# Attention scores with the set-apart k as weights and maxima two groups ahead, in a fused attention and mixture-of-experts kernel

## The chip, the cores and the metric

One Trainium2 chip, all 8 cores, each with two of the 16 batch rows (sequences of 512). No core talks to another. The metric is device time in microseconds, that of the slowest core.

## The reference

`x` is (16, 512, 128) in float32. With `xn` the layer norm of `x`, the result is `x + attention(xn) + ffn(xn)`.

```python
q, k, v = (xn @ Wq.T + bq), (xn @ Wk.T + bk), (xn @ Wv.T + bv)      # 16 heads of 8
scores = einsum('bhqd,bhkd->bhqk', q, k) / sqrt(8) + slope[h] * (pos_k - pos_q)
scores = where(causal, scores, -inf)
attention = (softmax(scores) @ v) @ Wo.T + bo
...
# ffn: 32 experts, gate = sigmoid(xn @ gate_w.T); two of four expert groups are kept (by their
# two best scores + bias), then the eight best experts, weights normalised and times 2.5
ffn = sum_e w[t, e] * (silu(xn @ Wg[e].T) * (xn @ Wu[e].T)) @ Wd[e].T + shared_expert(xn)
```

## The kernel before

A core handles two batches (B = 2) of 512 tokens. Each engine has its queue written out by hand, and semaphores join them. Two stages follow each other.

**The FFN stage.** Experts are taken in pairs, 17 units a batch (16 pairs and the shared expert), 34 in all. For unit k TensorE makes gate and up products (`project_unit`), three float32r passes each, for the weights are split into a rounded part (ScalarE, `round_w`) and a rest (GpSimd, `split_w`), and x likewise. ScalarE applies silu (`gate`), VectorE multiplies (`hide`), GpSimd weighs with the routing weight (`weigh`), and TensorE sums all units of a batch into one bank (`down`, float32). The up product of unit k waits until unit k - 2 is hidden. Routing (`pieces`, small VectorE operations on (128, 16) to (128, 128) tiles), layer norm of batch 1, projections of k, q and values, and the first head group's maxima stand beside units, at numbers written in tables (`ROUTING_AT`, `NORMALISE_AT`, `QK_AT`, `MAXIMA_AT`). The routing weights go to DRAM, and come back spread over partitions in chunks of two units, in a ring of four chunks, on SP's queue. Weighing and downs begin after unit 15; downs trail weighing by three units.

**The attention stage.** Heads are taken in groups of four, 8 groups (n = 0 to 7; four for each batch). k and q of a group lie as rows in `kq_rows`: high and low parts by heads, rows for the maxima, rows for the position term, and eight rows that mask roughly. To keep four heads apart in one product, an operand is multiplied with a mask of each head's rows ("set apart"). For group n:
- `maxima(n, r)`, five rounds of two blocks: q as weights against the set-apart k (four instructions of 128x512 on GpSimd), 14 products with the diagonal masks; VectorE reduces each pair of banks (`maximum`), merges and splits (`split_maxima`).
- `turn_maxima(n)` transposes; ScalarE copies them into q's rows (`move_maxima`); then q is set apart (`q_set_apart`: two heads on VectorE, one on ScalarE, one on GpSimd).
- `scores(n, p)`, 10 blocks: k as weights, the set-apart q moving, 512 columns each (four heads times 128 queries), alternating between two banks; ScalarE applies Exp to each.
- GpSimd clears the diagonals (`clear_diagonal`), TensorE multiplies with the values (`multiply(n, kb)`, float32, four heads side by side); sums are moved by ScalarE, transposed (`turn_sums`) and divided on VectorE.

The loop over n mixes the rest of group n + 1's maxima and the first two rounds of group n + 2's between the scores of n, in two pairs of banks of `quad`. In the last group TensorE adds the diagonal masks itself, and the end is done in halves (`half_turn_sums` and so on). After group 4 the heads of batch 0 are turned and projected.

## Time and profile before

| | |
|---|---|
| median of 3 runs | 198.06 us (196.32 to 198.45) |
| profiled execution, its own time | 196.72 us |
| its span, slowest core | 195.0 us (cores: 192.7 to 195.0) |
| TensorE busy | 176.7 us, 91% |
| VectorE, ScalarE, GpSimd busy | 128.7, 103.5, 111.6 us |
| granted clock of TensorE, by core | 0.973 to 0.998 |

The span is from the first to the last instruction of the slowest core; the execution's own time has 1.7 us more around it. TensorE's busy time overlaps itself, for a product's row shows its whole passage: the distance between the starts of two rows is what one costs in a stream.

### The profile page before, as it was taken

What the parts mean: (1) busy time and instruction counts of PE and PEld (TensorE: products, weight loads), DVE (VectorE), ACT (ScalarE), POOL (GpSimd) and SP (SyncE); (2) the same over time, 40 slices, a digit from 0 to 9 for tenths busy, and PEclk for the clock granted to TensorE, in tenths of its full rate; (3) what the DMA queues carried; (4) which work ended last, traced back from release to release, by engine and by line L of the source; (5) the groups of instructions that cost most, each with busy time, mean ns of one, the idle gap of its engine ahead of it and who ended that gap; (6) DMA issues with size and microseconds to landing.
All of it is one profiled execution on the core that took longest, in us unless ns stands there. A gap on an engine that the chain in (4) does not pass through costs nothing.

```text
span 195.0 us, 2726 instructions; the slowest of 8 cores (192.7 to 195.0 us)
## 1 busy us (share of the span) xinstructions
PE 176.7 (91%) x872; PEld 107.8 (55%) x872; DVE 128.7 (66%) x263; ACT 103.5 (53%) x203; POOL 111.6 (57%) x117
## 2 busy tenths in 40 slices
PE   5795878997999979999999999999998999998993
PEld 2274545864775646666666554646464557462442
DVE  1439999998533385354585299798888887885202
ACT  2385434563123241312355358787877876877860
POOL 3649411028942999972556717869695949534200
PEclk9998799999999999999999999999999999999999
DMA  4899500079989257992000003031301201000001
GB/s 116 213 300 219 169 2 0 30 208 235 235 201 241 69 174 197 211 219 62 0 0 3 0 0 73 10 63 21 74 6 37 49 0 54 5 0 0 0 3 54
DMA packets 11750, 17.32 MB, mean 89 GB/s; under 512 B 1976, under 2 KB 5432, under 8 KB 11576
## 3 DMA queue, kind: packets, MB, share of 16 engines
q1 hardware_dynamic: 11688, 16.63, 34.5%
q0 software_dynamic: 48, 0.52, 1.2%
q8 instruction: 7, 0.11, 0.2%
q14 instruction: 7, 0.06, 0.1%
HBM read 13.35 MB, written 0.66 MB: 72 GB/s over the span
## 4 chain that ended last, share of the span: by engine, by line
PE 63%; DVE 19%; ACT 7%; issue 4%; DMA 3%; SPq 2%; DVEq 0%; ACTq 0%
PE sums_ps L1006 14%; PE score_pair L1056 10%; DVE gate_up L763 7%; PE sums_ps L1083 6%; PE quad L1035 5%; PE quad L939 5%; PE quad L941 5%; PE quad L940 5%; ACT kq_rows L485 3%; DMA raw<-in_wu 3%; PE quad L1024 3%; PE misc_ps L935 2%; ACT hidden L562 2%; DVE hidden L741 2%; PE score_pair L1035 1%
## 5 line engine op out<-in xcount | busy, mean ns | idle before, releaser
L562 ACT ACTIVATE hidden<-score_pair 128x512 f32<-128x512 f32 x76 | 43.7, 597 | 18.8 <-PE score_pair L1056 16.6
L384 POOL TENSOR_TENSOR hidden<-hidden,raw 128x512 f32<-128x512 f32 x32 | 40.9, 1304 | 13.1 <-DVE hidden L741 10.6
L471 ACT ACTIVATE hidden<-quad 128x512 f32<-128x512 f32 x34 | 20.4, 600 | 50.5 <-PE quad L941 50.4
L741 DVE TENSOR_TENSOR hidden<-quad,hidden 128x512 f32<-128x512 f32 x34 | 23.3, 689 | 27.2 <-PE quad L941 23.9
L939 PE MATMUL quad<-xt_hi,gate_up 128*128 128x512 f32 x66 | 34.4, 521 | 6.0 <-DVE hidden L741 6.0
L786 DVE TENSOR_REDUCE parts<-quad 128x4 f32<-128x1024 f32 x28 | 33.9, 1222 | 8.0 <-PE quad L1035 7.7
L410 POOL TENSOR_TENSOR gate_up<-kq_rows,const 128x512 fp32r<-128x512 f32 x31 | 33.5, 1097 | 3.2 <-ACT kq_rows L485 3.2
L1056 PE MATMUL score_pair<-gate_up,kq_rows 120*128 120x512 f32 (+1 forms) x76 | 31.9, 452 | 3.0 <-DVE gate_up L763 2.7
L1006 PE MATMUL sums_ps<-hidden,wd 128*128 128x512 f32 x68 | 32.8, 592 | 0.0
L434 POOL TENSOR_SCALAR_AFFINE_SELECT hidden<-hidden 128x512 f32<-128x512 f32 x28 | 17.8, 634 | 21.7 <-ACT hidden L562 21.7
L941 PE MATMUL quad<-xt_lo,gate_up 128*128 128x512 f32 x66 | 26.6, 403 | 0.0
L940 PE MATMUL quad<-xt_hi,gate_up 128*128 128x512 f32 x66 | 26.5, 402 | 0.0
L1035 PE MATMUL quad<-gate_up,kq_rows 120*128 120x512 f32 x70 | 23.9, 409 | 0.1
L1056 PEld LDWEIGHTS score_pair<-gate_up,kq_rows 120*128 120x128 f32 (+1 forms) x76 | 13.9, 190 | 16.4 <-ACT hidden L562 6.8
L1083 PE MATMUL sums_ps<-hidden,values 128*32 128x256 f32 (+3 forms) x240 | 21.4, 437 | 0.4 <-ACT hidden L562 0.4
L763 DVE TENSOR_SCALAR gate_up<-kq_rows,const 128x512 fp32r<-128x512 f32 x22 | 19.5, 927 | 2.9 <-ACT kq_rows L485 2.5
L939 PEld LDWEIGHTS quad<-xt_hi,gate_up 128*128 128x128 f32 x66 | 12.7, 193 | 15.5 <-DVE hidden L741 9.3
L1006 PEld LDWEIGHTS sums_ps<-hidden,wd 128*128 128x128 f32 x68 | 12.6, 189 | 7.5 <-issue 4.9
L940 PEld LDWEIGHTS quad<-xt_hi,gate_up 128*128 128x128 f32 x66 | 12.8, 194 | 5.8 <-issue 4.1
L1035 PEld LDWEIGHTS quad<-gate_up,kq_rows 120*128 120x128 f32 x70 | 13.2, 190 | 3.3 <-issue 1.0
L374 POOL TENSOR_TENSOR gate_up<-raw,gate_up 128x512 fp32r<-128x512 f32 (+2 forms) x10 | 10.9, 1114 | 6.4 <-ACT gate_up L450 6.4
L941 PEld LDWEIGHTS quad<-xt_lo,gate_up 128*128 128x128 f32 x66 | 12.7, 192 | 3.0
(138 smaller groups left out, 200.7 us busy)
## 6 DMA issues: line engine op xcount, KB each, us to landing
raw<-wt_rows SPq DMA_DIRECT2D x32, 256.0 KB, 5.0
kq_rows<-kq_split SPq DMA_DIRECT2D x24, 128.0 KB, 3.1
wd<-in_wd SPq DMA_DIRECT2D x1, 1088.0 KB, 12.9
raw<-in_wg SPq DMA_DIRECT2D x3, 256.0 KB, 6.7
raw<-in_wu SPq DMA_DIRECT2D x3, 256.0 KB, 7.9
x_rows<-in_x SPq DMA_DIRECT2D x2, 256.0 KB, 4.8
kq_rows<-in_fixed POOLq DMA_DIRECT2D x1, 512.0 KB, 10.8
out<-result SPq DMA_DIRECT2D x1, 256.0 KB, 2.3
```

The costliest lines, as they stand in the source:

```text
L384: pool.tensor_tensor(slot, slot, spread[:, c % SPREAD_RING, r % CHUNK, :], ALU.mult).then_inc(weighted, 1)
L410: pool.tensor_tensor(out[n % 2][:, j, :], rows[n % GROUPS].bitcast(F32), mask, ALU.mult).then_inc(done, 1)
L562: act.activation(weights[:, kb, :, qb * P:(qb + 1) * P], bank("score", n, p).rearrange("p (j q) -> p j q", j=PER), ACT.Exp).then_inc(score ...
L763: V.tensor_scalar(out[n % 2][:, j, :], rows[n % GROUPS].bitcast(F32), const[:, own + j:own + j + 1], None, ALU.mult).then_inc(done, 1)
L786: V.tensor_reduce(out[:, (4, 5, 3, None, 2)[r], :], ps.rearrange("p i (j k) -> p j i k", j=PER), AX.XY, ALU.max, negate=True).then_inc(don ...
L939: pe.matmul(out, lhs[0], rhs[0], start=True, stop=False)
L940: pe.matmul(out, lhs[1], rhs[0], start=False, stop=False)
L941: return pe.matmul(out, lhs[0], rhs[1], start=False, stop=True)
L1006: pe.matmul(ffn_ps[:, :], wd[:, tile(u)], hidden[:, k % HIDDEN_RING, :], start=u == 0, stop=u == UNITS - 1).then_inc(summed, 1)
L1035: last = pe.matmul(out.rearrange("p (j k) -> p j k", j=PER), q_rows[g][0:ROWS, tile(qb)], k_apart[n % 2][0:ROWS, :, tile(kb)], start=True, ...
L1056: last = pe.matmul(out.rearrange("p (j q) -> p j q", j=PER), k_rows[n % GROUPS][rows, tile(kb)], q_apart[n % 2][rows, :, tile(qb)], start= ...
L1083: last = pe.matmul(out[32 * j:32 * j + 32, (first - start) * P:(end - start) * P], values[:, b, at:at + 32], weights[:, kb, j, first * P:e ...
```

## The change

**Scores.** q is no longer set apart. The set-apart k, whose mask now lets each head's rows of maxima and the masking rows through too, becomes the weights, and plain q rows move: for k block t and each of four heads one product of 512 - 128 t columns, 16 instead of 10. They fill pairs of banks, two heads a pair: (block 0), (blocks 1 and 3 together), (block 2), each twice, so six score uses and six exponentials a group, of 2 x 512, 2 x 512 and 2 x 256 columns. The order of the multiplication is blocks 0, 1, 3, 2, and block 2's stands in the next group's stretch.

**Banks.** Three pairs (two of `quad`, one of `score_pair`) rotate over scores and maxima; each use waits for the reader of the pair's last use.

**A group ahead.** While group n's scores run, the maxima of n + 2 are made; those of groups 0 and 1 stand beside units 23 to 33. `split_maxima` goes to GpSimd from group 1 on. `kq_rows` holds all eight groups, so k and q of batch 1 are filled in at unit 21 (12 DMAs of 128 KB on SP), and the fixed rows are fetched once for each batch (two DMAs of 512 KB on GpSimd's queue). Weights of the exponentials have two buffers. In the last group the diagonals are cleared on GpSimd as in the others.

**FFN stage.** The first routing stands at units 0, 4, 4, 4, 5, 5, 5, 6, 6, 7, 8, 9, instead of 0, 0, 1, 1, 3, 3, 4, 5, 6, 6, 7, 8. k and q: ScalarE rounds straight from PSUM, VectorE makes the rest (`split_kq`; was ScalarE twice and GpSimd). No scores and no Exp stand between the last downs. `weigh` waits for unit 14 at least.

```diff
-SCORES = [(kb, qb) for kb in range(TILES) for qb in range(kb, TILES)]
+SEGMENT = [0, 512, 1024, 896]
+MULTIPLY = [0, 1, 3, 2]
+SCORES = [(0, 0), (0, 1), (1, 0), (1, 1), (2, 0), (2, 1)]
...
-        SPLIT_ATTENTION_AT, QK_AT, VALUES_AT, ROWS_AT = 10, ((12, 13), (19, 21)), (17, 18), (12, 13, 15, 18)
-        K_APART_AT, MAXIMA_AT, MAX_TURN_AT, Q_APART_AT = ((21, 22, 22, 22), (25, 29, 33, 31)), (23, 24, 25, 27, 28), 30, (31, 31, 30, 31)
-        MAXIMA_BEFORE, SCORES_BEFORE, EXPONENTIALS_BEFORE = (1, 2), (1, 4), (2, 2)
-        NORMALISE_AT = (8, 9, 11)
-        ROUTING_AT = ((0, 0, 1, 1, 3, 3, 4, 5, 6, 6, 7, 8), (12, 12, 12, 12, 12, 12, 12, 13, 13, 17, 19, 20))
         BESIDE = [(10, ("kq", 0, 0)), (12, ("kq", 0, 1)), (16, ("values", 0)), (18, ("kq", 1, 0)), (20, ("kq", 1, 1)), (21, ("values", 1))]
         BESIDE += [(k, ("max", 0, i)) for i, k in enumerate((23, 24, 25, 26, 27))]
         BESIDE += [(k, ("max", 1, i)) for i, k in enumerate((29, 30, 31, 32, 33))]
         TURN_AT = 29
         ROWS_AT = (13, 21)
         K_APART_AT = (20, 21, 21, 22)
         NORMALISE_AT = (7, 8, 11)
         ROUTING_AT = ((0, 4, 4, 4, 5, 5, 5, 6, 6, 7, 8, 9), (12, 12, 12, 12, 12, 12, 12, 13, 13, 16, 17, 19))
...
         slots = []
         for n in range(NG - 1):
             for i in range(NS):
                 slots.append(("score", n, i))
                 if n + 2 < NG and i < NM:
                     slots.append(("max", n + 2, i))
         USES += [(i % 3, use) for i, use in enumerate(slots)]
         USES += [((2, 1)[i % 2], ("score", NG - 1, i)) for i in range(NS)]
...
             def scores(n, i):
                 kb, h = SCORES[i]
                 out = take_pair("score", n, i)
                 if i == 0:
                     pe.wait_ge(misc_free, MISC_FREE["max", n])
                 blocks = [(kb, 0)] + ([(3, 3 * P)] if kb == 1 else [])
                 for block, (t, at) in enumerate(blocks):
                     for j in range(2):
                         last = pe.matmul(out[:, j, at:at + S - t * P], k_apart[n % 4][:, 2 * h + j, tile(t)], q_rows[n][:, t * P:], start=block == 0, stop=(t, at) == blocks[-1])
```

The queues for group n from 1 to 5 are then. TensorE: scores 0, maxima 0, scores 1, multiply(n - 1, 2), maxima 1, turn_maxima(n + 1), scores 2, maxima 2, scores 3, turn_sums(n - 1), multiply(n, 0), maxima 3, scores 4, multiply(n, 1), maxima 4, scores 5, multiply(n, 3), where maxima are those of n + 2. VectorE: maximum 0, 1, 2, divide(n - 1), maximum 3, 4, merge. ScalarE: exponentials 0, 1, move_sums(n - 1), move_maxima(n + 1), exponentials 2 to 5. GpSimd: k of group n + 3 set apart for head 0, clear 0, head 1, clear 1, clear 3, heads 2 and 3, clear 2, split_maxima(n + 2).

## Rows read from the trace of the kernel before

**Rows 1.** Busy time by stretch of core 0: window, length, engines, clock, DMA
```profile
20.00:40.00 20.00, 17.09 (x75) 12.32 (x74) 18.79 (x71) 8.75 (x19) 3.56 (x3) 0.96 0.17 52
...
130.00:140.00 10.00, 9.52 (x61) 5.38 (x61) 8.49 (x14) 7.80 (x17) 7.79 (x9) 1.00 0.19 40
```

**Rows 2.** The chain of waits at the end of a group: start, us, what
```profile
128.15 0.27 ACT kq_rows L485
...
128.44 1.68 DVE gate_up L763 x2
...
130.16 0.50 PE score_pair L1056
```

**Rows 3.** The timeline of TensorE in one group: start, duration, line, output, count, idle
```profile
120.57 0.63 PE L1035 MATMUL quad<-gate_up,kq_rows 120*128 120x512 f32 x2
121.03 0.40 PE L1056 MATMUL score_pair<-gate_up,kq_rows 120*128 120x512 f32 x1
...
121.72 0.50 PE L1056 MATMUL score_pair<-gate_up,kq_rows 120*128 120x512 f32 x1
122.06 0.40 PE L1035 MATMUL quad<-gate_up,kq_rows 120*128 120x512 f32 x1
...
128.30 1.42 PE L1083 MATMUL sums_ps<-hidden,values 128*32 128x384 f32 x16
130.16 0.50 PE L1056 MATMUL score_pair<-gate_up,kq_rows 128*128 128x512 f32 x1 [0.44 <-DVE gate_up L763]
```

**Rows 4.** Instruction groups by shape, VectorE, ScalarE, GpSimd: busy us, mean ns
```profile
L786 DVE TENSOR_REDUCE parts<-quad 128x4 f32<-128x1024 f32 x28 | 33.9, 1222 | 8.0 <-PE quad L1035 7.7 <-PE quad L1024 0.3
...
L562 ACT ACTIVATE hidden<-score_pair 128x512 f32<-128x512 f32 x76 | 43.7, 597 | 18.8 <-PE score_pair L1056 16.6 <-PE score_pair L1024 1.2
L577 ACT COPY sums_t<-sums_ps 128x512 f32<-128x512 f32 x7 | 4.1, 583 | 0.0
L562 ACT ACT_TABLE_LOAD x1 | 1.3, 1283 | 0.6 <-PE score_pair L1056 0.6
L584 ACT COPY sums_t<-quad 128x256 f32<-128x256 f32 x1 | 0.4, 372 | 0.5 <-PE quad L1083 0.5
...
L410 POOL TENSOR_TENSOR gate_up<-kq_rows,const 128x512 fp32r<-128x512 f32 x31 | 33.5, 1097 | 3.2 <-ACT kq_rows L485 3.2
L434 POOL TENSOR_SCALAR_AFFINE_SELECT hidden<-hidden 128x512 f32<-128x512 f32 x28 | 17.8, 634 | 21.7 <-ACT hidden L562 21.7
```

**Rows 5.** The chain of waits: 128-column products and transposes of TensorE in succession
```profile
50.09 0.89 PE score_pair L1019 x8
...
124.31 0.44 PE misc_ps L935 x4
```

**Rows 6.** The chain of waits: last downs, first score and last sums of group 7
```profile
109.90 1.72 PE sums_ps L1006 x4
...
181.09 0.50 PE score_pair L1056
...
189.24 0.38 ACT sums_t L584
```

**Rows 7.** The timelines of VectorE and TensorE at the first maxima
```profile
69.58 3.59 DVE L763 TENSOR_SCALAR gate_up<-kq_rows,const 128x512 fp32r<-128x512 f32 x3
...
73.43 0.71 PE L1035 MATMUL score_pair<-gate_up,kq_rows 120*128 120x512 f32 x2 [1.37 <-DVE gate_up L763]
```

**Rows 8.** The timeline of VectorE in the routing, and the landing of expert weights
```profile
14.90 1.32 DVE L673 TENSOR_TENSOR hi<-choice 128x64 f32<-128x64 f32 x1
...
28.06 0.69 DVE L741 TENSOR_TENSOR hidden<-quad,hidden 128x512 f32<-128x512 f32 x1
...
39.38 0.22 DVE L673 TENSOR_TENSOR hi<-choice 128x64 f32<-128x64 f32 x1
...
44.24 0.69 DVE L741 TENSOR_TENSOR hidden<-quad,hidden 128x512 f32<-128x512 f32 x1
...
DMA to landing us min/median/max: 4.0/6.3/11.6
```

More of the change, by code:

```diff
@@ L524, in _ @@
                 gate(k)
-                for b in range(B):
-                    for w in range(2):
-                        if k == QK_AT[b][w] + 1:
-                            round_qk(2 * b + w)
+                for at, use in BESIDE:
+                    if k == at and use[0] == "kq":
+                        round_kq(*use[1:])
                 if k == XT1:
@@ L788, in split_maxima @@
             def split_maxima(n):
[L789 to L795 removed]
                 dve.wait_ge(max_merged, n + 1)
[L797 to L799 removed]
+                dve.wait_ge(zeroed, 2)
```

557 lines of the change are left out of this document (254 added, 303 removed).

## The prediction

> **What bounds the kernel now.** Read the busy time by stretch first [rows 1]. In the groups TensorE is busy 9.5 of 10 us at the full clock; between 14 and 47 us it waits, and there VectorE is the full engine (18.79 of 20 us). So the span is the sum of TensorE's work from 47 us on, its waits, and a VectorE-bound start. Then read the chain of waits over one head group [rows 2]. The groups start at 120.23, 130.16, 140.12 and 150.17, 9.95 apart, and each ends in one loop: the maxima are turned, ScalarE copies them into the q rows, VectorE sets two heads apart (1.68 us), and the first score product starts at once. The timeline of TensorE's rows [rows 3] shows how little that costs: the multiplication begun at 128.30 runs 1.42 us, the next score starts at 130.16, so 0.44 us is idle. The other 9.4 is work: 14 products for maxima and 10 for scores at 0.23 each (120.57 to 121.03 holds two), 5.5 together; multiplications 0.36 + 1.00 + 1.42 = 2.8; the transposes 0.45; and about 0.1 more at each of five places where a float32r product follows float32 work (121.72 to 122.06 is 0.34 for one product).
>
> **A group in the steady part (n = 1 to 5).** The change takes q's four setting-apart instructions away and turns the maxima two groups ahead, so the loop of [rows 2] no longer closes and its 0.44 is gone. What is late next? Three PSUM pairs now serve scores and maxima alternately in eleven uses, and each use waits for the reader of the use three before. I laid the order of the new queue out with these durations. A maximum takes 1.22 [rows 4]. An exponential over 1024 columns isn't there; copies from PSUM take 0.372 for 256 columns and 0.583 for 512, so 512 more columns are 0.42 and such an exponential is 0.597 + 0.42 = 1.0 (six a group, 4.9 in all, for ten at 0.545, 5.5). The 10 score products become 16: four of 512, four of 384, four of 256, four of 128 columns, 5120 as before. At 0.23 per 512 they would cost 0.18 for 384 and 0.13 to 0.15 for 256. A float32r product of 128 columns isn't in the trace. From below it is bounded by a transpose of the same shape, 0.11 (four in 0.44), from above by the 512-column product, 0.23; beside it stands the value projection, whose 128-column products take 0.22 each (0.89 for four, each two instructions) [rows 5]. I take 0.22, the nearest real product. Scores are then 0.94 + 0.72 + 0.6 + 0.88 = 3.1 for 2.35 (2.6 at the low end).
> The Trainium skill's "TensorE: Matmul & The Clock Gate", section Back-to-back issue gap, gives about 81 ns per product at 128 columns for streams with weight loads; by it these four would cost 0.3, not 0.88, and the sum below would be some 3 us lower over the groups. No row here has that case.
> Now the walk, times from a group's first score: score 0 to 0.57; the next use (maxima 0) needs the pair that the last maxima of the group before used: its reduction starts 0.2 after its product and takes 1.22, while only 0.25 + 0.36 + 0.57 of other work lies between, so it starts at 0.86; score 1 to 1.8, multiplication of block 2 to 2.35, maxima 1 (three products) to 3.15, score 2 to 4.1, maxima 2 to 4.55; score 3 waits for the reduction of maxima 1 and ends at 5.4; transposes to 5.9; multiplication 0 to 6.9 (its mask was ready at 3.6); maxima 3 to 7.9; score 4 to 8.2; multiplication 1 to 9.0; maxima 4 to 9.8; score 5 and multiplication 3 to 10.5. So 10.5 against 9.95: 0.3 of waits on reductions, as large as what was removed, and 0.75 more products. VectorE (6.6 of 10.5), ScalarE (6.6) and GpSimd (four 1.04 and four 0.63, 7.2 with two small splits) do not bound it. With the low price it is 10.2. Group 4 carries heads and projection, 1.5 us of work, of which 0.3 fills the wait: 11.7 against 11.0. Five groups: 53.7 for 50.9, **+2.8** (+1.3 to +3.5; -2.5 if no wait and no break were left).
>
> **Start of attention.** Before, four scores and two rounds of maxima of group 1 lie between the last downs, and the table load of Exp (1.28 us) with them, hidden. After, all of group 1's maxima stand beside the last units: nine more products before the end of the downs (+2.1), four scores fewer (-0.9), two breaks fewer (-0.3): **+0.9**. Group 0 then starts from nothing: score 0 ends at 0.57, Exp's table loads in the open, its exponential ends at 3.05, and maxima 1 of group 2 needs that pair, 1.5 us of wait. The same walk ends at 11.15. Before, from the end of the downs (111.62) to 120.23, it is 8.6 [rows 6]: **+2.5**. The table's cover is gone; that is its price. The skill's "ScalarE: Activation LUTs", What ACT_TABLE_LOAD costs, puts 1.38 us of drain on top of 1283 ns; the row [rows 4] shows the 1283 ns alone; with the drain group 0 would be 1.4 longer.
>
> **The last two groups.** Group 6 has no maxima to make: ScalarE sets it. Exponentials 0 and 1 end at 2.6, sums and maxima are moved by 4.2, exponential 3 ends at 6.15, GpSimd's clearing (0.63 [rows 4]) at 6.8, multiplication 1 at 7.65, the rest at 8.35: **-1.6** on 9.94. In group 7 the masks on TensorE go, and GpSimd clears its four diagonals, with two pairs instead of four banks. Exponential 1 ends at 3.3 (its score stands behind multiplication 2 of group 6), sums moved 3.85, exponentials 2 and 3 at 4.85 and 6.3, clearing 7.0, multiplication 1 7.9, score 5, its exponential 8.9, clearing 9.55, the last multiplication 10.4. Before it is from 181.09 to 189.24, where the sums are copied [rows 6], 8.15: **+2.2**. What follows is unchanged.
>
> **FFN stage.** At 69.58 three settings-apart of k stand in a row on VectorE (3.59 us, GpSimd weighing beside them) and TensorE's first maxima wait until 73.43, 1.37 idle [rows 7]. After, they are spread over units 20 to 22, so the first maxima after unit 23 find them done: **-1.5**. Maxima of group 1 need a hide (0.61) and a reduction (1.22) per step of 2.3 to 3 us: hidden.
> The DMAs are moved too: fixed rows are fetched twice on GpSimd's queue (0.5 MB more at 9 us, while weights land), and twelve transfers of k and q for batch 1, at about 0.6 each, go through SP at unit 21 ahead of the spread of chunk 9 and later. The ring is three steps ahead (some 9 us), the queue is late by 7 plus 5 of landing; weighing then waits about 4 us, and the downs trail it by three units, so I price it at nothing, with 3 us if that cover is too short.
>
> **Start, 14 to 47 us.** While GpSimd splits weights, VectorE's operations on SBUF take as long as GpSimd's: 1.32 for what takes 0.22 alone [rows 8]; the six such rows of the first routing lose about 5.8 us, the one of the second 1.1. The skill's "SBUF — State Buffer", Who interferes with whom, says that a VectorE instruction with two SBUF inputs blocks against a GpSimd one that reads SBUF: by that rule, which the rows bear out, hides (one PSUM input, 0.69 throughout) and reductions are free.
> After, unit 4 is hidden at 18.3, but then eleven routing operations stand there, ScalarE waits for the last weight chunk (the latest landing was 11.6 us after its issue [rows 8], and the last chunk is issued at 7.4 to 9.2), so GpSimd splits it at 21 to 23.5, against the next pieces: hide 5 at 22.1, hide 6 at 25.4 (before 28.06 [rows 8]). From there the same pieces, plus two splits of k and q now on VectorE (1.3) and a wait of 1.4 for q's rounding at unit 12: hide 12 at 36.2, hide 13 at 43.35 (44.24 [rows 8]). **-1.0**, between -3 (chunk early, no waits) and +1 (chunk late behind the second fetch).
>
> **The sum.** 195.0 - 1.0 - 1.5 + 0.9 + 2.5 + 2.8 - 1.6 + 2.2 = 199.3, 4.3 more. The profiled execution took 196.72 for a span of 195.0, so 201.0. It lies 1.3 below the median of 198.06 and near the lowest, 196.32; I keep 201.0.
>
> **Rivals.** (1) *The pairs never wait and the start gains its 3 us.* For: TensorE's floor without waits and breaks is near 9.4, and ten exponentials become six. Against: the reductions of 1.22 stand in the slots. Groups -2.5 instead of +2.8, start -3, the openings as above: 195.0 - 3 - 1.5 + 0.9 + 2.2 - 2.5 - 1.6 + 2.0 = 191.5, time 193 to 195. Chance 0.22. (2) *Narrow products are cheap.* 0.11 for 128 columns, group 10.0 to 10.2, less wait in the last group: about +1.5, time 198. For it the transposes, against it the value products. Chance 0.24. (3) *SP's twelve transfers decide.* Weighing starves once its lag passes three units: +3 on my sum, 204. Chance 0.08. (4) *It does not remove the loop.* If the maxima of the next group were still turned last, it would show as TensorE waiting for the copy of maxima before each first score; the order of the queues rules it out save for a late GpSimd split (0.8 us of slack): in my range. My forecast keeps 0.46.
> About 1% is what a measurement can tell from no change. Forecast and (3) are slower; (2) mostly within; (1) faster: 0.22 faster, 0.26 within, 0.52 slower. The range reaches from the edge of (1) to beyond the forecast with part of (3): 194.0 to 204.5.
>
> **What would show it.** Groups 10.2 to 10.6 apart, idle before maxima 0 and score 3 with VectorE's reduction as releaser; Exp's table load after the last down with 1.5 us idle on TensorE; last sums copied 10.4 after the last group's first score; no wait at the first maxima. It is wrong if 128-column products start 0.11 apart, if groups are under 9.9, or if unit 16 starts more than 2 us earlier than now.

## The result, and the profile after

| | before | after |
|---|---|---|
| median of 4 runs | 197.19 us | 211.78 us (210.53 to 212.14) |
| ratio | | 1.071, interval 1.062 to 1.079 |
| span of the slowest core, profiled execution | 195.0 | 208.8 (core 1), for a time of 210.53 |

The changed kernel is 7% slower. The prediction said 201.0 us, between 194.0 and 204.5: the sign was right, the size far off. In some executions of every version the cores of one die or of both show a lower granted clock and the time is some per cent longer; ratios leave those executions out, and none is given where too few others are left.

First the page, busy time of the slowest core and the clock row (40 slices of 5.2 us; a digit is the granted clock in tenths of the full one, 9 for 90% or more):

```profile
PE 183.7 (88%) x916; PEld 115.2 (55%) x916; DVE 117.6 (56%) x235; ACT 93.7 (45%) x161; POOL 103.3 (49%) x125
...
PEclk9999969997899999999999999999999999999965
```

The clock has three dips: the sixth slice (26 to 31 us, right behind the long wait at the start), slices 10 and 11 (47 to 57 us), and the last two. None was in the sum. The first costs nothing that the marks show: from hide 6 to hide 12 it is 12.0 us on all eight cores, five with this dip and three without. The busy time by stretch answers to [rows 1], core 1:

```profile
20.00:40.00 20.00, 12.69 (x46) 8.27 (x45) 14.70 (x64) 8.15 (x17) 3.54 (x3) 0.91 0.32 70
130.00:140.00 10.00, 9.76 (x63) 5.84 (x66) 6.38 (x9) 6.15 (x12) 6.35 (x11) 1.00 0.01 2
...
22.00:24.00 2.00, 0.00 (x0) 0.00 (x0) 0.00 (x0) 0.32 (x1) 0.00 (x0) 1.00 0.89 183
...
50.00:52.00 2.00, 2.00 (x6) 1.20 (x5) 1.24 (x2) 0.60 (x1) 1.28 (x2) 0.50 0.99 266
...
200.00:204.00 4.00, 3.44 (x24) 1.65 (x25) 0.86 (x4) 0.74 (x2) 0.33 (x1) 0.52 0.00 0
```

Between 20 and 40 us VectorE was the full engine before (18.79 of 20) and now has 14.70: the stage waits for something else. From 22 to 24 us no engine works but ScalarE at the very end (0.32), and only the DMA engines are busy (0.89). In a head group TensorE works 9.76 of 10 us, more than the 9.52 of before, and a group still got longer. Half clock (0.50, 0.52) stands at 50 to 52 us and in the last 8 us.

Where the 13.8 us of span came from, by marks of the slowest cores (core 0 before, core 1 after), beside the terms of the prediction:

| stretch | predicted | measured |
|---|---|---|
| start, to TensorE's unit 15 | -1.0 | +3.83 (48.82 for 44.99) |
| unit 15 to the first down, without the moved projection of the values (0.89) | 0 | +1.24 |
| from there to the end of the downs, values put back | -0.6 (-1.5 and +0.9) | -0.4 |
| group 0 | +2.5 | +2.4 |
| groups 1 to 5 | +2.8 | +3.6 |
| group 6 | -1.6 | -0.9 |
| group 7 and the end | +2.2 | +4.0 |
| sum | +4.3 | +13.8 |

Six of the nine and a half microseconds missed are in the first two lines. The start, VectorE's timeline on core 1:

```profile
18.16 0.69 DVE L714 TENSOR_TENSOR hidden<-quad,hidden 128x512 f32<-128x512 f32 x1 [0.83 <-ACT hidden L468]
18.77 0.97 DVE L646 TENSOR_TENSOR hi<-choice 128x64 f32<-128x64 f32 x1
...
21.15 0.18 DVE L660 TENSOR_TENSOR group_score<-hi,lo 128x16 f32<-128x16 f32 x1
25.44 0.69 DVE L714 TENSOR_TENSOR hidden<-quad,hidden 128x512 f32<-128x512 f32 x1 [4.12 <-ACT hidden L468]
...
40.71 0.69 DVE L714 TENSOR_TENSOR hidden<-quad,hidden 128x512 f32<-128x512 f32 x1 [1.16 <-PE quad L910]
43.01 0.75 DVE L742 SCALAR_TENSOR_TENSOR kq_split<-score_pair,bq,kq_split 128x512 fp32r<-128x512 f32 x1 [1.61 <-ACT kq_split L499]
```

Hide 4 is at 18.16 as predicted, the routing operations run nearly without GpSimd beside them, and then VectorE waits 4.12 us for ScalarE. ScalarE's timeline and the landing of the expert weights (shortest, median and longest of ten transfers) tell why:

```profile
23.68 0.62 ACT L447 CAST gate_up<-raw 128x512 fp32r<-128x512 f32 x1 [5.62 <-DMA raw<-in_wu]
...
DMA to landing us min/median/max: 3.7/6.3/15.8
```

The last chunk takes 15.8 us from issue to landing (11.6 before [rows 8]). ScalarE's queue has its rounding ahead of the silu of unit 5, so ScalarE, and behind it hide 5, TensorE and GpSimd, stand still for a chunk that unit 13 is the first to need. Then comes the second hole, at unit 12, TensorE's timeline of core 1:

```profile
48.82 0.50 PE L908 MATMUL quad<-xt_hi,gate_up 128*128 128x512 f32 x1 [3.05 <-DVE hidden L714]
...
49.38 0.40 PE L910 MATMUL quad<-xt_lo,gate_up 128*128 128x512 f32 x1
...
51.29 0.63 PE L909 MATMUL quad<-xt_hi,gate_up 128*128 128x512 f32 x1
51.72 0.63 PE L910 MATMUL quad<-xt_lo,gate_up 128*128 128x512 f32 x1
52.14 1.64 PE L986 MATMUL score_pair<-wv,xt_raw 128*128 128x128 f32 x8
```

TensorE is idle for 3.05 us (1.56 before, in the same place). The first products behind that still start 0.23 apart, then 0.43 (51.29 to 51.72): the granted clock has gone from 1.00 to 0.50, 2.4 GHz to 1.2. The split of q and its wait (0.75 and 1.61 us above) and seven steps of batch 1's routing lie between hides 12 and 13, 7.35 us apart where it was 6.34.

The groups, by the chain of waits of core 1 (start, us, what):

```profile
126.84 1.24 DVE parts L758
128.12 0.73 PE quad L994 x2
128.85 0.46 PE quad L1012 x2
...
130.54 0.25 PE score_pair L996
130.81 1.24 DVE parts L758
132.09 0.78 PE score_pair L1012 x4
...
135.70 0.78 PE sums_ps L1037 x8
...
137.41 1.24 DVE parts L758
```

Two reductions of 1.24 us stand in the chain of each of groups 1 to 4, ahead of maxima 0 and of score 3, the two places that the prediction named, and only the second in group 5. The chain repeats after 10.57 us (126.84 to 137.41). Groups 1, 2 and 3 take 10.56 to 10.59, group 5 takes 10.25, and group 4, which also turns and projects the heads of batch 0, 12.52 (11.03 before). Part of the last is a wait of TensorE for ScalarE's copy of the turned heads, for only multiplication 3 (0.43 us) lies between; TensorE's timeline:

```profile
170.71 1.13 PE L1055 MATMUL misc_ps<-wo,heads_t 128*128 128x128 f32 x8 [0.52 <-ACT heads_t L536]
```

The exponential of 1024 columns and the load of its table, groups by shape:

```profile
L549 ACT ACTIVATE hidden<-quad 128x1024 f32<-128x1024 f32 x11 | 11.1, 1024 | 1.4 <-PE quad L1012 1.3
...
L549 ACT ACT_TABLE_LOAD x1 | 1.3, 1283 | 6.5 <-PE quad L1012 6.5
```

1.02 us for the predicted 1.0, and the table load in the open.

### The profile page after: what moved, and what is told of

Its sections match the earlier page's. It is cut to its first block, busy times and chain, and to the rows that moved or that the text cites. A ratio compares the mean times of both kernels' runs of the same rounds, so it can differ in the third digit from the quotient of the medians.

```text
span 208.8 us, 2759 instructions; the slowest of 8 cores (205.1 to 208.8 us)
## 1 busy us (share of the span) xinstructions
PE 183.7 (88%) x916; PEld 115.2 (55%) x916; DVE 117.6 (56%) x235; ACT 93.7 (45%) x161; POOL 103.3 (49%) x125
## 4 chain that ended last, share of the span: by engine, by line
PE 65%; DVE 12%; DMA 8%; ACT 7%; SPq 3%; issue 3%; POOL 1%; ACTq 0%; DVEq 0%
PE sums_ps L975 14%; DMA raw<-in_wu 8%; PE sums_ps L1037 8%; DVE parts L758 6%; PE quad L908 5%; PE quad L910 5%; PE quad L994 5%; PE quad L909 5%; PE score_pair L994 5%; PE quad L1012 5%; ACT hidden L549 3%; PE score_pair L1012 2%; PE misc_ps L904 2%; PE quad L996 2%; PE score_pair L996 2%
## 5 line engine op out<-in xcount | busy, mean ns | idle before, releaser
L383 POOL TENSOR_TENSOR hidden<-hidden,raw 128x512 f32<-128x512 f32 x32 | 40.5, 1295 | 38.2 <-DVE hidden L714 26.5
L758 DVE TENSOR_REDUCE parts<-quad 128x4 f32<-128x1024 f32 x16 | 19.4, 1225 | 12.5 <-PE quad L996 6.4
L416 POOL TENSOR_TENSOR gate_up<-kq_rows,const 128x512 fp32r<-128x512 f32 x24 | 24.6, 1040 | 0.0
L758 DVE TENSOR_REDUCE parts<-score_pair 128x4 f32<-128x1024 f32 x16 | 19.5, 1222 | 3.5 <-PE score_pair L996 2.8
L402 POOL TENSOR_SCALAR_AFFINE_SELECT other_weights<-other_weights 128x512 f32<-128x512 f32 x16 | 10.0, 635 | 22.3 <-ACT other_weights L549 22.3
L1012 PE MATMUL quad<-kq_rows,gate_up 128*128 128x512 f32 (+3 forms) x82 | 19.8, 343 | 0.7 <-DVE parts L758 0.7
L402 POOL TENSOR_SCALAR_AFFINE_SELECT hidden<-hidden 128x512 f32<-128x512 f32 x16 | 10.0, 636 | 17.5 <-ACT hidden L549 17.5
L549 ACT ACTIVATE other_weights<-quad 128x1024 f32<-128x1024 f32 (+1 forms) x15 | 13.1, 883 | 10.5 <-PE quad L1012 10.5
L1012 PEld LDWEIGHTS quad<-kq_rows,gate_up 128*128 128x128 f32 x82 | 13.8, 189 | 7.1 <-DVE parts L758 2.9
L549 ACT ACTIVATE hidden<-quad 128x1024 f32<-128x1024 f32 (+1 forms) x16 | 14.0, 891 | 7.9 <-PE quad L1012 7.9
L975 PEld LDWEIGHTS sums_ps<-hidden,wd 128*128 128x128 f32 x68 | 12.6, 190 | 8.6 <-issue 6.7
L994 PE MATMUL quad<-gate_up,kq_rows 120*128 120x512 f32 x40 | 15.1, 441 | 1.6 <-ACT hidden L549 1.4
## 6 DMA issues: line engine op xcount, KB each, us to landing
kq_rows<-in_fixed POOLq DMA_DIRECT2D x2, 512.0 KB, 13.8
```

What stands on the lines that cost most here:

```text
L383: pool.tensor_tensor(slot, slot, spread[:, c % SPREAD_RING, r % CHUNK, :], ALU.mult).then_inc(weighted, 1)
L416: pool.tensor_tensor(k_apart[n % 4][:, j, :], k_rows[n].bitcast(F32), mask, ALU.mult).then_inc(k_apart_full[n % 4], 1)
L549: act.activation(weights[n % 2][:, 2 * h:2 * h + 2, SEGMENT[kb]:SEGMENT[kb] + width], pair("score", n, i)[:, :, 0:width], ACT.Exp).then_in ...
L758: V.tensor_reduce(out[:, (4, 5, 3, None, 2)[r], :], ps.rearrange("p i (j k) -> p j i k", j=PER), AX.XY, ALU.max, negate=True).then_inc(dve ...
L975: pe.matmul(ffn_ps[:, :], wd[:, tile(u)], hidden[:, k % HIDDEN_RING, :], start=u == 0, stop=u == UNITS - 1).then_inc(summed, 1)
L994: last = pe.matmul(out[:, i, :].rearrange("p (j k) -> p j k", j=PER), q_rows[n][0:ROWS, tile(qb)], k_apart[n % 4][0:ROWS, :, tile(kb)], st ...
```

## The experiments

Times are medians, ratios are to the kernel before. Since the slowest core changes from run to run, the marks below are medians over the eight cores of the profiled execution. "Hole" is TensorE's idle time ahead of unit 15; "to the end" is from unit 15's first product to the end of the downs.

| | hide 5 | hide 12 | 12 to 13 | hole | to the end | end of downs |
|---|---|---|---|---|---|---|
| before | 26.8 | 38.1 | 6.35 | 1.56 | 65.3 | 110.8 |
| after | 25.0 | 40.2 | 7.35 | 3.05 | 67.25 | 115.9 |
| fixed_late | 23.4 | 38.0 | 7.35 | 3.05 | 67.5 | 113.7 |
| round_late | 21.4 | 38.2 | 7.35 | 3.05 | 67.2 | 113.5 |
| before_routing | 24.0 | 39.2 | 6.35 | 1.56 | 65.3 | 112.1 |
| old_start | 26.8 | 39.6 | 7.35 | 3.05 | 68.3 | 115.5 |
| old_fixed | 26.7 | 39.1 | 7.35 | 3.05 | 67.5 | 114.3 |
| split_late | 24.8 | 40.1 | 6.86 | 2.55 | 66.8 | 114.9 |
| filled | 24.9 | 40.2 | 7.35 | filled | 66.1 | 114.4 |
| values_late | 25.3 | 40.6 | 7.36 | 3.05 | 67.15 | 115.65 |
| start_repaired | 22.9 | 39.4 | 6.86 | filled | 66.0 | 113.0 |

Each row is one profiled execution, and the columns differ in how well they repeat. The changed kernel and four variants of below have one and the same start; their medians lie between 39.4 and 40.2 at hide 12 and between 115.2 and 115.9 at the end of the downs. The kernel before and k_early, equal up to unit 20, have 38.1 and 37.3 at hide 12. So a difference of less than 0.8 us between two rows shows nothing in these two columns, nor in that of hide 5, while the medians of "12 to 13" and "hole" repeat to 0.02. The times spread as well: values_late and reordered, whose marks hardly move, have ratios of 1.059 and 1.063 where the changed kernel has 1.071, so the causes are read from the marks and not from a difference of 1% in the time.

### What holds hide 5 back

**fixed_late.** The second fetch of the fixed rows is issued behind the splits.

```diff
-            for b in range(B):
-                pool.dma_start(kq_rows[R_MAX:, b * GROUPS:(b + 1) * GROUPS, :, :], dram["fixed"]).then_inc(fixed_in, 16)
+            pool.dma_start(kq_rows[R_MAX:, 0:GROUPS, :, :], dram["fixed"]).then_inc(fixed_in, 16)
             for c in range(1, len(W_CHUNKS)):
                 split_w(c)
+            pool.dma_start(kq_rows[R_MAX:, GROUPS:NG, :, :], dram["fixed"]).then_inc(fixed_in, 16)
```

> The changed kernel with one edit: the second fetch of the fixed rows (0.5 MB) is issued on GpSimd's queue behind the splitting of the expert weights, not ahead of it. Theory (the second fetch crowds the last weight chunk out; ScalarE waits for it in order, and hide 5 comes at 25.4): the chunk lands 2 to 4 us earlier, hide 13 moves from 48.1 to 44 to 46, and the time falls by 2 to 4 us, to a ratio of 1.05 to 1.06. Rival (the chunk is late because SP's own 3 MB ahead of it saturate the DMA engines, whatever GpSimd adds): under 1 us, ratio 1.07.

Measured: 208.62 us, ratio 1.051 (1.043 to 1.059). Of the ten weight transfers the slowest takes 11.2 to 12.6 us to land by core (13.5 to 16.0 in the changed kernel, 10.4 to 12.5 in the kernel before), hide 12 is back at 38.0, the 38.1 of before, and the end of the downs comes 2.1 us earlier. Theory held: the place of the extra 512 KB costs 2.1 us by itself.

**fixed_both.** Both fetches behind the splits.

```diff
+            for c in range(1, len(W_CHUNKS)):
+                split_w(c)
             for b in range(B):
                 pool.dma_start(kq_rows[R_MAX:, b * GROUPS:(b + 1) * GROUPS, :, :], dram["fixed"]).then_inc(fixed_in, 16)
-            for c in range(1, len(W_CHUNKS)):
-                split_w(c)
```

> The changed kernel with both fetches of the fixed rows behind the splitting of the expert weights. Theory: another 0.5 MB out of the way of the last weight chunk, 4 to 5 us less than the changed kernel in all, ratio 1.045 to 1.05, and ScalarE's wait for the chunk nearly gone. Rival as for the single fetch: no difference.

Measured: 212.24 us (208.80 to 213.47, no ratio), so the time doesn't tell whether the expected gain came. The last landing is 8.0 to 9.1 us after its issue, and ScalarE no longer waits for it on any core. Yet on cores 0 to 3 hide 5 is at 23.2 to 24.6, no earlier than with one fetch moved (23.0 to 25.0). VectorE's timeline of core 0 shows what is next:

```profile
18.08 0.69 DVE L714 TENSOR_TENSOR hidden<-quad,hidden 128x512 f32<-128x512 f32 x1 [0.83 <-ACT hidden L468]
18.69 0.98 DVE L646 TENSOR_TENSOR hi<-choice 128x64 f32<-128x64 f32 x1
19.60 1.31 DVE L647 TENSOR_TENSOR lo<-choice 128x64 f32<-128x64 f32 x1
20.95 1.17 DVE L650 TENSOR_TENSOR hi<-hi 128x32 f32<-128x32 f32 x1
22.04 0.18 DVE L651 TENSOR_TENSOR lo2a<-hi 128x32 f32<-128x32 f32 x1
...
23.38 0.69 DVE L714 TENSOR_TENSOR hidden<-quad,hidden 128x512 f32<-128x512 f32 x1
```

GpSimd splits weights here from 14.40 to 22.07, and three of the routing operations take 0.98, 1.31 and 1.17 us instead of about 0.2. They have two inputs in SBUF; the hides, with one input in PSUM, keep their 0.69, also under the splits. The trace agrees in this with the Trainium skill's "SBUF — State Buffer", Who interferes with whom: a VectorE instruction with two SBUF inputs contends with a GpSimd instruction that reads SBUF.

**round_late.** ScalarE rounds the last chunk behind the silu of unit 6 instead of 4.

```diff
-        ROUND_W_AT, ROUND_ATTENTION_AT = (1, 3, 4), 7
+        ROUND_W_AT, ROUND_ATTENTION_AT = (1, 3, 6), 7
```

> The changed kernel with ScalarE's rounding of the last weight chunk at unit 6 instead of unit 4; the DMAs stay. Theory A (ScalarE's queue, standing at the chunk, is what stops units 5 and 6): gates 5 and 6 run before it, VectorE's routing goes on in that time, 2 to 4 us less. Theory B (the chunk itself is late and unit 6 is reached long before it lands at 23.7): the wait only moves behind gate 6 and at most 2 us is won. Rival C (GpSimd's split then falls on the routing of units 6 to 8, each VectorE operation on SBUF 1.3 instead of 0.3): nothing is won.

Measured: 209.57 us (207.03 to 211.75, no ratio). The chunk lands as late as ever (14.0 to 17.2 us after its issue), ScalarE waits 1.8 instead of 4.8 us for it at the median (2.7 instead of 5.9 on core 4), hide 5 starts 3.5 us earlier, hide 12 is at 38.2, and the end of the downs comes 2.4 us earlier. Theory A is the nearest. Either cure, an earlier landing or a later wait, takes the 2 us of delay of hide 12 away, so this 2.1 us is one loss with two causes: late bytes, and a queue that waits for them too early.

### Whether the packed routing costs or gains

**before_routing.** The kernel before with the new places of the first batch's routing.

```diff
-        NORMALISE_AT = (8, 9, 11)
-        ROUTING_AT = ((0, 0, 1, 1, 3, 3, 4, 5, 6, 6, 7, 8), ...
+        NORMALISE_AT = (7, 8, 11)
+        ROUTING_AT = ((0, 4, 4, 4, 5, 5, 5, 6, 6, 7, 8, 9), ...
```

> The kernel before with one edit: the first routing and the layer norm of batch 1 at the units of the changed kernel (0, 4, 4, 4, 5, 5, 5, 6, 6, 7, 8, 9 and 7, 8, 11). It tells the placement apart from the rest of the start. Theory (the placement alone is harmless, the fetch is not): with one fetch the last chunk lands at 19.6, ScalarE waits 1 to 2 us, and the time is within 1% of before, ratio 0.99 to 1.01. Rival (the placement is the loss: eleven operations ahead of hide 5 and a stand of ScalarE): ratio 1.02 to 1.03. Third, the placement as intended frees VectorE of GpSimd: 0.98.

Measured: 201.43 us, ratio 1.018 (1.010 to 1.025), nearest the rival. At the median of the cores the placement loses 1.1 us at hide 12 and 1.3 at the end of the downs, little more than two executions differ by; the time is 3.2 us longer. The profiled execution shows why the slowest core can lose more: core 2 begins at half clock (8.7 to 19.0 us) and has hide 12 at 43.6, and cores 1 and 6 wait 1.6 us for the first maxima. The timeline of VectorE, core 0:

```profile
20.51 0.98 DVE L673 TENSOR_TENSOR hi<-choice 128x64 f32<-128x64 f32 x1
21.42 1.32 DVE L674 TENSOR_TENSOR lo<-choice 128x64 f32<-128x64 f32 x1
22.78 1.17 DVE L677 TENSOR_TENSOR hi<-hi 128x32 f32<-128x32 f32 x1
...
25.21 0.69 DVE L741 TENSOR_TENSOR hidden<-quad,hidden 128x512 f32<-128x512 f32 x1
```

Hide 5 is 2.8 us earlier than before at the median (24.0 for 26.8), but more operations lie behind it, and hide 12 is at 39.2. Three, not six, of the operations still run under a split. ScalarE waits for the last chunk on six of the eight cores here, up to 2.7 us, and on one, 1.3 us, in the kernel before.

**old_start.** The changed kernel with the old places (the same two lines back).

> The changed kernel with the first batch's normalisation and routing operations back at the units where they stood before; everything else as changed. Theory (the packing of eleven routing operations between hide 4 and hide 5 costs by itself, as it did on the kernel before, +1.2 on the first down): first down, median of the cores, falls from 53.2 to 51.8 to 52.2 us, time about 1.2 below 211.8. Rival (the late last weight chunk sets hide 5 whatever VectorE has to do): hide 5 still starts at 25 or later, first down stays within 0.4 of 53.2.

Measured: 210.36 us, ratio 1.060 (1.052 to 1.068). Hide 12 comes 0.6 earlier, the first down 0.5, the end of the downs 0.4, which is no more than two executions differ by. The expected 1 to 1.4 us at the first down did not come. Hide 5 is at 26.8, where the kernel before has it.

**old_fixed.** Old places and the late fetch together.

> The changed kernel with the old routing places and the second fetch of the fixed rows behind the splitting of the weights. Theory (landing and placement are separate losses that add): the last chunk lands within 12.4 us of its issue, hide 5 starts near 22.5, first down 49.6 to 50.4, of the 5.4 us lost at the start 3.0 to 3.8 come back, and the rest, 1.6 to 2.4, sits behind unit 10: the splits of k and q on VectorE, the wait for q's rounding at unit 12, and TensorE's idle time ahead of unit 16. Rival (they overlap, both only keep hide 5 from starting): first down stays above 50.8, no better than the 51.1 of the fetch alone.

Measured: 210.02 us, ratio 1.061 (1.055 to 1.067). The rival holds: hide 12 at 39.1 is no better than the 38.0 of the late fetch alone, first down 51.7. Hide 5 stays at 26.7: with the old places the late chunk isn't what holds it. With the weights in time the packed places look like the better ones on the changed kernel (by 1.1 us at hide 12, 0.8 against the run repaired below, which has the same start), and like the worse ones on the kernel before. These differences are near the spread of the marks; whether the order really turns, and why, stays open. Landing and placement don't add.

### The hole at unit 12 and the clock behind it

**split_late.** VectorE splits q behind hide 15 instead of hide 12.

```diff
-                    if k == at and use[0] == "kq":
+                    if use[0] == "kq" and k == (15 if use[1:] == (0, 1) else at):
                         split_kq(*use[1:])
```

> The changed kernel with VectorE's split of batch 0's q moved from behind hide 12 to behind hide 15. Theory (that split and its wait for ScalarE's rounding, 0.75 and 1.61 us ahead of the routing operations, hold hide 13 back and leave TensorE idle 3.05 instead of 1.56 us, after which the clock falls): hide 12 to hide 13 takes 5.7 to 6.4 us instead of 7.35, TensorE's idle time ahead of unit 15 falls to 1.0 to 2.0, the half clock behind it is gone on all cores, and the end of the downs comes 2.5 to 3.5 us earlier than 115.9. Rival (the clock has another cause): 1.0 to 1.4 earlier only, unit 15 and 16 still at 0.43 per product on most cores.

Measured: 209.59 us, ratio 1.055 (1.046 to 1.063). The hides are 6.86 apart and the hole is 2.55, not 1.0 to 2.0: both theories' sizes were missed. VectorE's first routing operation now shows the wait:

```profile
39.69 0.69 DVE L714 TENSOR_TENSOR hidden<-quad,hidden 128x512 f32<-128x512 f32 x1 [1.15 <-PE quad L910]
42.15 0.23 DVE L641 TENSOR_SCALAR th<-th 128x128 f32<-128x128 f32 x1 [1.78 <-ACT th L457]
```

and ScalarE's timeline what it is:

```profile
41.27 0.69 ACT L499 ACTIVATE kq_split<-score_pair,bq 128x512 fp32r<-128x512 f32 x1 [1.69 <-PE score_pair L910]
41.85 0.27 ACT L457 ACTIVATE th<-misc_ps 128x128 f32<-128x128 f32 x1
```

ScalarE has q's rounding ahead of the gate scores that the routing needs. Taking q's split off VectorE only moved the wait to the next item of the same queue. Behind the hole of 2.55 us four of eight cores keep the full clock, where one of eight did behind 3.05; to the end it is 66.8 instead of 67.25.

**filled.** Twelve products whose result nothing uses, in the hole.

```diff
+                if k == 15:
+                    for _ in range(12):
+                        pe.matmul(ffn_ps[:, :], wqk_hi[:, 0, :], xt_hi[:, 0, :], start=True, stop=True)
                 project_unit(k)
```

> The changed kernel with twelve products of 512 columns that serve nothing, 2.8 us of work, in TensorE's idle time ahead of unit 15; no result is changed. Theory (the half clock behind that idle time is 2.1 us of the loss by itself): unit 15 starts no later, its products take 0.23 instead of 0.43 each, from its start to the first down 3.6 instead of 5.7 us, end of the downs 1.5 to 2.2 us earlier on the cores that had the half clock. Rival (the clock falls for another reason, or the idle time was cheaper than the filling): the products stay at 0.43 or unit 15 starts later, no gain over 0.3 us.

Measured: 208.99 us, ratio 1.053 (1.044 to 1.063). Theory held: hide 13 is where it was, and on all eight cores the half clock behind the hole is gone. TensorE, core 0:

```profile
47.27 0.50 PE L908 MATMUL quad<-xt_hi,gate_up 128*128 128x512 f32 x1 [0.25 <-DVE hidden L714]
47.60 0.39 PE L909 MATMUL quad<-xt_hi,gate_up 128*128 128x512 f32 x1
...
50.84 1.02 PE L975 MATMUL sums_ps<-hidden,wd 128*128 128x512 f32 x2
```

From unit 15 to the first down 3.57 us; core 0 of the changed kernel needs 5.71 (47.33 to 53.04). To the end it is 66.1 to 66.2 on every core, and 66.1 to 68.5 without the fillers. The clock costs 0 to 2.4 us by core, 1.2 at the median.

**values_late.** The values of batch 0 projected behind unit 17, as before.

```diff
-(16, ("values", 0))
+(17, ("values", 0))
```

> The changed kernel with the value projection of batch 0 behind unit 17, as before, instead of behind unit 16. Theory (from unit 15 on TensorE is never idle, so the place of this work only moves the first down, a mark, and costs nothing): first down 0.9 to 1.7 us earlier, the end of the downs and the time unchanged within 0.4 us. Rival (it delays the downs and all behind them): both marks 0.9 or more earlier, time 0.9 below.

Measured: 210.56 us, ratio 1.059 (1.050 to 1.067). The first down comes 1.1 us earlier (52.1), the end of the downs 0.2 earlier: by the marks a moved mark, as the theory had it. The time is 1.2 us shorter, which the rival asked for, but the intervals of the two ratios overlap and no mark shows where it would come from.

**start_repaired.** All of these together (late fetch, late rounding, late split, fillers, values), and the early table load of below.

> The changed kernel with all single repairs of the start together: second fetch of the fixed rows behind the splits, ScalarE's rounding of the last weight chunk behind the gate of unit 6, q's split behind hide 15, fillers ahead of unit 15, values behind unit 17, and the exponential's table loaded early. Theory (the start explains 5 us, and it is these steps; the table 1.3; the rest is in the groups): end of the downs at 109.8 to 111.3 instead of 115.9 (before 110.8), turn of group 1's maxima 2.59 behind it, time 204 to 206, ratio 1.025 to 1.04, the head groups still 10.6 apart. Rival (the repairs overlap, and another wait holds VectorE at the start): end of the downs above 112.5, ratio above 1.04.

Measured: 205.22 us, ratio 1.034 (1.026 to 1.043). Time as the theory, end of the downs as the rival: 113.0 at the median, 111.0 to 115.6 by core. The cores are of two kinds. On 0, 1, 2 and 6 it is 111.0 to 112.2, on 3, 4, 5 and 7 113.8 to 115.6, and those four begin at half clock; TensorE, core 4, then core 6:

```profile
15.36 0.63 PE L912 MATMUL quad<-xt_lo,gate_up 128*128 128x512 f32 x1
```

```profile
11.64 0.39 PE L912 MATMUL quad<-xt_lo,gate_up 128*128 128x512 f32 x1
```

The granted clock from 12 to 16 us is 0.50 on cores 3, 4, 5 and 7, and 1.00 on the others. The kernel before has such cores too (0.50 on 2, 6 and 7), the changed kernel two with a shorter dip (0.78 and 0.94), so this is no part of the change. In this run the four cores that have it end the downs 3 us later at the median; in the kernel before their marks lie among those of the others. On the cores at full clock from 12 to 16 us, the end of the downs is 111.6 (median of four) for 115.95 (median of six) of the changed kernel and 110.6 (median of four) of the kernel before: 4.4 of 5.3 us are back.

### The groups

**reordered.** Maxima 1 and 4 each one place earlier in TensorE's queue, ahead of a multiplication.

```diff
-                if n:
-                    multiply(n - 1, 2)
                 if n + 2 < NG:
                     maxima(n + 2, 1)
+                if n:
+                    multiply(n - 1, 2)
...
                 scores(n, 4)
-                multiply(n, 1)
                 if n + 2 < NG:
                     maxima(n + 2, 4)
+                multiply(n, 1)
```

> The changed kernel with two places of TensorE's queue changed: maxima 1 ahead of the multiplication of block 2, and maxima 4 ahead of the multiplication of block 1, nothing else. Theory (the groups are 10.6 apart because score 3 and the next group's maxima 0 each wait for a reduction that starts too late, with too little work in between): 0.57 and 0.84 us of work move into the two gaps, both waits vanish, and the groups come 9.9 to 10.1 apart, 2.5 to 3.5 us less in all, ratio 1.053 to 1.058. Rival (TensorE's own work, narrow products and a late weight load at each of eleven uses, is the bound): groups stay above 10.4, under 1 us.

Measured: 210.91 us, ratio 1.063 (1.052 to 1.075); groups 10.5 apart instead of 10.6. The forecast was missed. The chain of waits of core 0:

```profile
128.50 1.04 ACT other_weights L549
129.58 0.74 PE score_pair L994 x2
...
131.37 0.52 PE quad L1012 x4
131.89 0.52 PE quad L994 x2
132.41 0.53 PE score_pair L1012 x4
```

The reductions are gone from the chain, but maxima 1, now earlier, waits for the exponential of score 0 (1.04) in its pair. With three pairs there is a reader in each slot. The rows with x4 are prices without waits: two products of 384 and two of 128 columns take 0.52.

**half_reduce.** The reductions of groups 2 to 7 read only 64 of each 128 columns; half of the candidates for these maxima are left out.

```diff
+                half = slice(0, P if n < 2 else P // 2)
-                    V.tensor_reduce(..., ps.rearrange("p i (j k) -> p j i k", j=PER), AX.XY, ...)
+                    V.tensor_reduce(..., ps.rearrange("p i (j k) -> p j i k", j=PER)[:, :, :, half], AX.XY, ...)
```

> The changed kernel with VectorE's reductions reading only the first 64 of 128 columns of each head's block (maxima of groups 2 to 7 leave the other half out), so each takes about 0.7 us instead of 1.22; TensorE's and ScalarE's work is the same. Theory (reductions set the period): the same gain as reordering the queue, groups 9.9 to 10.1 apart. Rival (TensorE's work is the bound): no change. Third (the exponentials, 1.03 each, are next to wait for): 10.2 to 10.4.

Measured: 207.24 us, ratio 1.046 (1.035 to 1.058). With reductions of 0.69 us groups 1 to 3 are 9.83 apart, and nothing but TensorE's work is left in the chain, core 3:

```profile
131.65 0.52 PE quad L1013 x4
132.17 0.52 PE quad L995 x2
...
141.49 0.52 PE score_pair L1013 x4
```

Theory held: the length of the reductions sets the period, 0.75 us a group. It also gives the floor of the new order, 9.83 against the 9.95 of before: without these waits the change would have gained 0.1 in such a group, while group 4 still takes 11.75 for 11.03.

**early_table.** One exponential of a spare column ahead of the real ones, so that the table is loaded under the last downs.

```diff
+            act.activation(exp_spare[:, :], const[:, C_POW:C_POW + 1], ACT.Exp)
             for n in range(NG - 1):
                 exponentials(n, 0)
```

> The changed kernel with one exponential of a (128, 1) column on ScalarE ahead of the first scores' exponential, so Exp's table is loaded under the last downs. Theory (the open table load costs what the forecast said): 1.3 us less, the first group 9.7 instead of 11.0, ratio 1.064. Rival (score 1 and the reductions would have stopped TensorE in that time anyway): under 0.5 us.

Measured: 209.18 us, ratio 1.056 (1.047 to 1.065). From the end of the downs to the turn of group 1's maxima 2.59 instead of 3.88: 1.29 back, the 1283 ns of the load's row. The Trainium skill's "ScalarE: Activation LUTs", What ACT_TABLE_LOAD costs, would add a drain of 1.38; no run here shows one.

**mask_on_tensor.** The last group's diagonals masked by TensorE again instead of GpSimd (sixteen products of 128 columns, no clearing).

```diff
+                    for block, (t, at) in enumerate(blocks):
+                        for j in range(2):
+                            last = pe.matmul(out[:, j, at:at + P], mask_r[:, :], ident_r[:, :], start=False, stop=(t, at) == blocks[-1])
```

> The changed kernel whose last group's diagonals are masked by TensorE (16 products of 128 columns more) instead of cleared by GpSimd. Theory (the last group is long because exponential, clearing and multiplication stand in line four times): 1 to 1.5 us less at the end. Rival (the order of two pairs and the place of score 1 behind group 6's multiplication set it, and 16 products at 0.11 to 0.13 cost 2 us): nothing or up to 0.5 us worse.

Measured: 212.63 us, ratio 1.073 (1.063 to 1.083); from the last turn to the end 23.7 instead of 23.1. The rival holds: GpSimd's clearing isn't what makes the last group long.

**repaired.** Old places, late fetch, early table.

> The same as the kernel with the old routing places and the late second fetch, and one dummy exponential ahead of the first real one, so that the table is loaded under the last downs. Theory (three losses that add): 1.3 us faster than that kernel, from the end of the downs to the turn of group 1's maxima 2.59 instead of 3.88; against the kernel before still slower, ratio 1.02 to 1.04, as the head groups' 10.6 against 9.95 and the longer last group stay. Rival (the losses of the start and the table overlap): no more than 0.5 us faster than the kernel without the dummy.

Measured: 207.71 us, ratio 1.049 (1.043 to 1.056), 2.3 us under old_fixed, of which the marks show 1.29 up to the turn of group 1's maxima and 0.5 at the end of the downs. The table's gain adds to the start's; the ratio expected was too low.

**k_early.** The kernel before, k of group 0 set apart one unit earlier.

```diff
-        K_APART_AT, ... = ((21, 22, 22, 22), ...
+        K_APART_AT, ... = ((20, 21, 21, 22), ...
```

> The kernel before, with the k of group 0 set apart one unit earlier, at units 20, 21, 21 and 22 instead of 21, 22, 22 and 22. Theory (the three settings-apart in a row hold the hides back, and TensorE's first maxima idle 1.37 us for them): the wait ahead of the first maxima shrinks below 0.5 us, and the downs, which follow the same hides, end 0.7 to 1.5 us earlier; ratio 0.993 to 0.997. Rival (VectorE has to do the same work before unit 23 whatever its order, and TensorE waits elsewhere for the same hides): the wait moves, the end of the downs stays within 0.3 us and the ratio is 1.00.

Measured: 197.76 us (12 runs) for 198.31 (17), ratio 0.998 (0.994 to 1.002): no difference that can be measured. The 1.37 us of [rows 7] turned out to be there on core 0 alone; the other seven cores of the kernel before have no wait for VectorE at the first maxima, and take 65.2 to 65.3 us from unit 15 to the end of the downs where core 0 takes 66.5. In k_early no core has the wait, and all eight take 64.9 to 65.0: 0.3 us of gain that the marks show and the time is too coarse for. No version here beat the kernel before by more than can be measured.

## Why the prediction was wrong, step by step

**Start, 14 to 47 us: the failed step.** It was priced at -1.0, with +1 as its worst. Measured: +5.07 on the slowest cores (+3.83 and +1.24), +3.15 and about +1.1 at the median. By parts, at the median: the late chunk and ScalarE's early wait for it 2.1 (shown by fixed_late and round_late, each by itself), the longer block at unit 12 1.0 (7.35 for 6.35, and split_late moved half of it), and the half clock behind the hole 1.2 (shown by filled). The prediction had seen the chunk, the rounding's place and the second fetch, but its sum took the landing of 11.6 from the kernel before as if 512 KB more on the way cost nothing, and allowed 2 us for them in its range; the landing was 15.8, and the loss of the whole start 6.1 more than the sum had. Its mechanism for GpSimd against VectorE was right and for once harmless: the chunk came so late that the routing was over. The block at unit 12 was forecast at 7.15 and was 7.35; what was not asked is what TensorE's idle time does to its clock, a term that the sum put at nothing. 1.56 us of it left the clock whole on all eight cores before, and 3.05 us halved it on seven of eight.

**The FFN wait, -1.5 and +0.9.** The +0.9 for nine more products, four fewer and the breaks is 66.1 for 65.3 at the median, so +0.8. The -1.5 was a wait of core 0 alone; on the slowest cores it seems to come out, since core 0 was the slowest before, but the other seven had nothing to gain. GpSimd's weighing waited for SP's late transfers up to 6.15 us on core 0 and 8.4 on core 3, more than the 4 of the estimate, and the downs still never waited: rival (3) did not occur.

**Group 0, +2.5.** +2.4. The load in the open and its wait are as predicted (1.29 came back by hiding it).

**Narrow products, 0.22 for 128 columns.** Wrong end. Two products of 384 columns and two of 128 take 0.52 together where the walk had 0.8. With 0.17 for a wide one, an estimate by its columns from the 0.23 of 512, a narrow one costs about 0.1. The 0.11 of the transposes was the nearer row, and the prediction's own sign of being wrong, narrow products 0.11 apart, came. The Trainium skill's "TensorE: Matmul & The Clock Gate", Back-to-back issue gap, has about 81 ns for a product of 128 columns in a stream with weight loads; the trace is nearer to that than to the value projection's 0.22.

**Groups 1 to 5, 10.5 and 11.7.** 10.6 in groups 1 to 3, though the products were cheaper by 0.56 us a group, eight products of 384 and 128 columns taking 1.04 for 1.6: so rival (2) had the price right and its conclusion, 10.0 to 10.2, wrong. That 10.5 and 10.6 agree is in part luck. The walk had 10.2 of work and 0.3 of waits on reductions; half_reduce shows 9.83 of work and puts 0.75 down to the reductions, so two errors cancel. The places of the waits and their releaser were right. The walk left out that the first product behind a wait takes 0.34 instead of 0.23. The 0.8 us by which the five groups missed is group 4's: 12.5 for the walk's 11.7, which let the heads fill a wait where they brought one of 0.52. (The prediction's list of TensorE's work in a group of before adds up to 9.3, not to the 9.4 or 9.5 that the sentence needs; nothing in the sum hangs on it.)

**Group 6, -1.6; group 7, +2.2.** -0.9 and +4.0. Of the last term 1.8 is clock: cores 1 and 3, the two slowest, are at 0.51 and 0.56 from 8.8 to 2 us ahead of their end and take 24.9 and 24.6 us from the last turn, the other six, at full clock, 23.1. Without that it is the +2.2 of the forecast. From 196 to 200 us, ahead of it, TensorE is busy for 2.55 of 4 us. In all runs of the changed kernel and its variants 29 of 120 cores have this dip, and none of the 24 of the kernel before and its variants. That the idle time of the longer last group brings it is likely, but no run here filled that time, so it isn't shown.

**The sum.** Missed by 9.5: start 6.1, group 7's clock 1.8, groups 1 to 5 0.8, group 6 0.7, the rest 0.1. The range was too narrow because the unknowns of the start were given 2 us together and the clock was taken to stay as before.

## What to carry to other kernels

A transfer that "isn't needed yet" is still paid for when it shares the way with one that is, and when an in-order queue has its consumer ahead of urgent work: look for the wait's place in the queue, not only for the data's first use. When a change lengthens an idle time of TensorE, price what follows at half clock too; the slowest core is often one that has it, as cores 1 and 3 were here by the dip in the last group. And before a wait is booked as a gain, look whether all cores have it.

## What the runs showed of the hardware

- The same hole in TensorE's work gives different clocks on the cores of one run: behind 3.05 us of idle time one core of eight kept the full clock (to the end 66.1), two had 68.4, the others 67 to 67.5. Over the twelve runs with this hole 17 of 96 cores kept a granted clock of 1.00 in the 8 us from unit 15 on; behind 2.55 us four of eight did, behind 1.56 us all 24 of three runs, and with the hole filled all eight.
- Ten queued weight transfers beside 512 KB more from GpSimd's queue: the slowest landed 13.5 to 16.0 us after its issue by core, with the 512 KB moved away 11.2 to 12.6, with 1 MB moved away 8.0 to 9.1.
- Two float32r products of 384 and two of 128 columns in a stream take 0.52 us, as long as 2.3 products of 512 columns for the columns of two: these narrow products cost little more than their columns.
- The clock at the very start differs by core and run: in the kernel before three of eight cores ran from 12 to 16 us at half of it, in another variant four.
- Hiding an activation table load of 1283 ns gave back 1.29 us, which is its own row.
